# Swapped operands in the build's f32 products, and pass 3 of a graph network in the form of the other passes, with out-degrees summed by VectorE and ScalarE

**Profile.** The page is one execution under the profiler, slowest core; times in us unless marked ns, Lnnn a source line. Parts: engine busy times, 40 slices in busy tenths (PEclk is TensorE's granted clock), DMA queues, the critical chain, the costliest instruction groups (busy, mean ns, idle before and its releaser), DMA issues.

```text
span 2425.8 us, 58263 instructions
## 1 busy us (share of the span) xinstructions
PE 2056.0 (85%) x19090; PEld 1734.6 (72%) x19090; DVE 1587.7 (65%) x4597; ACT 1035.3 (43%) x2106; POOL 1060.5 (44%) x946
## 2 busy tenths in 40 slices
PE   1049778999999777899998887989999999999898
PEld 1048767888888777888888787885555555899555
DVE  6688899888888899988888888731123310143323
ACT  0036676666666677666666575640111100010111
POOL 4646777666666777766666666500000000000011
PEclk9996888666666899766668686669999999999999
DMA  4423444333333334333334242329888798877785
GB/s 115 113 47 117 127 122 135 111 111 112 112 111 110 116 114 133 113 112 112 111 112 137 87 136 87 92 85 337 271 271 271 247 306 287 272 240 212 249 282 150
DMA packets 235424, 387.22 MB, mean 160 GB/s; under 512 B 63091, under 2 KB 172170, under 8 KB 228585
## 3 DMA queue, kind: packets, MB, share of 16 engines
q1 hardware_dynamic: 202918, 352.42, 44.9%
q0 software_dynamic: 32448, 34.04, 6.9%
HBM read 299.84 MB, written 86.43 MB: 159 GB/s over the span
## 4 chain that ended last, share of the span: by engine, by line
PE 63%; DVE 19%; issue 8%; ACT 4%; DMA 2%; POOL 2%; DVEq 1%; SPq 0%; ACTq 0%; POOLq 0%
PE PS L1602 22%; PE PS L1461 14%; PE PS L1452 6%; PE PS L1473 6%; PE PS L1439 6%; PE PS L1442 4%; DVE OHW L652 3%; PE PS L1599 3%; DVE KWH L636 3%; DVE KOH L626 2%; DVE LOH L626 2%; PE PS L1547 2%; ACT pairs L1281 1%; DVE ea L589 1%; POOL G L896 1%
## 5 line engine op out<-in xcount | busy, mean ns | idle before, releaser
L896 POOL DMA_INDIRECT G<-y_dram,srcc x850 | 949.9, 1118 | 446.8 <-issue 280.2
L1252 ACT ACTIVATE pairs<-PS 128x500 fp8e4<-128x500 f32 (+1 forms) x650 | 396.6, 619 | 490.0 <-PE PS L1442 247.6
L1602 PE MATMUL PS<-ring,XB 125*128 125x500 fp8e4 (+1 forms) x2600 | 558.6, 370 | 2.3 <-DMA ring<-at_dram 2.3
L1439 PE MATMUL PS<-KOH,LOH 128*128 128x100 f16 x3125 | 443.7, 246 | 119.5 <-DVE KWH L636 71.9
L1461 PE MATMUL PS<-Y,W 125*125 125x64 f32 x2500 | 475.6, 363 | 0.0
L1461 PEld LDWEIGHTS PS<-Y,W 125*125 125x125 f32 x2500 | 455.0, 279 | 0.0
L1602 PEld LDWEIGHTS PS<-ring,XB 125*128 125x128 f16 x2600 | 255.9, 99 | 257.2 <-issue 9.3
L1439 PEld LDWEIGHTS PS<-KOH,LOH 128*128 128x128 f16 x3125 | 325.5, 128 | 146.1 <-issue 83.8
L984 POOL DMA_DIRECT2D out<-OUTS x12 | 15.9, 1324 | 833.0 <-DVE OUTS L851 778.2
L1281 ACT ACTIVATE pairs<-PS 125x1024 fp8e4<-125x1024 f32 (+1 forms) x350 | 327.1, 935 | 38.9 <-PE PS L1452 38.0
L1452 PE MATMUL PS<-ident_b,pairs 128*128 128x128 bf16 x2500 | 259.6, 261 | 96.1 <-ACT pairs L1281 93.6
(11 more groups left out here) (215 smaller groups left out, 1608.4 us busy)
## 6 DMA issues: line engine op xcount, KB each, us to landing
ring<-at_dram SPq DMA_DIRECT2D x240, 640.0 KB, 4.7
ea<-edge_attr SPq DMA_DIRECT2D x52, 1088.0 KB
at_dram<-pairs SPq DMA_DIRECT2D x50, 800.0 KB
a_dram<-pairs SPq DMA_DIRECT2D x50, 768.0 KB
ring<-a_dram SPq DMA_DIRECT2D x60, 640.0 KB, 4.4
G<-y_dram,srcc POOLq DMA_INDIRECT x850
ring<-at_dram SPq DMA_DIRECT2D x20, 320.0 KB, 2.9
a_dram<-pairs SPq DMA_DIRECT2D x50, 32.0 KB
```

The costliest lines, as they stand in the source:

```text
L896: e.indirect_dma_start(out=to, out_offset=None, in_=table, in_offset=bass.IndirectOffsetOnAxis(ap=index, axis=axis)).then_inc(s, 16)
L1252: e.activation(to, frm, ACT.Copy, scale=CSC, saturate=False).then_inc(cnt_out, 1)
L1439: ins = e.matmul(PS[:, g % 2, at], LOH[:, t, :], KOH[:, t, :], start=True, stop=True)
L1602: ins = e.matmul(sums, XB[:, PLANE[p], h, 0:P], at_unit[0:BN, s, 0:n, k, 0:BN], start=h == 0, stop=h == NB - 1)
```

**Starting point.**

| engine | busy us | share | instructions |
|---|---|---|---|
| TensorE matmul (PE) | 2056.0 | 85% | 19090 |
| TensorE weight load (PEld) | 1734.6 | 72% | 19090 |
| VectorE (DVE) | 1587.7 | 65% | 4597 |
| ScalarE (ACT) | 1035.3 | 43% | 2106 |
| GpSimd (POOL) | 1060.5 | 44% | 946 |

**Computes.**

```python
# layer 0: weighted sum over edges
h = segment_sum(sigmoid(edge_attr @ ps_w.T) * (x * cj)[src], dst) * ci
# layer 1: two SAGE convolutions (mean over in-edges), relu between
mean = segment_sum(x[src], dst) / max(in_degree, 1)
out  = mean @ W_l.T + b_l + x @ W_r.T
# layer 2: mean over in-edges and mean over out-edges
agg_in  = segment_sum(x[src], dst) / max(in_degree, 1)
agg_out = segment_sum(x[dst], src) / max(out_degree, 1)
out = x @ W_self + b_self + 0.5 * (agg_in @ W_s2d + b_s2d) + 0.5 * (agg_out @ W_d2s + b_d2s)
# layer 3: sum over in-edges, then two linear maps
out = ((segment_sum(x[src], dst) + (1 + eps) * x) @ W1 + b1) @ W2 + b2
```

**Patch.** Two parts. In the build, the f32 products of layer 0 exchange their operands: the 64 feature columns are the weights and 125 columns of W or OHW the moving operand, so the sum comes out transposed, and ScalarE copies it out and TensorE turns it by a product with the identity.

In pass 3 the features are the weights and 500 count columns the moving operand, as in the other passes; the sum goes through AGT and a weight matrix, and is scaled by 1/out-degree afterwards. The out-degrees are summed while passes 0, 1 and 2 have the counts in the ring: VectorE adds the four blocks of one unit of each group (unit 2, 3 or 4) to a running sum, ScalarE sums another (unit 0 or 1 in passes 0 and 1) with ten summing copies in two halves. A unit's slot is loaded again only after these reads.

```diff
 def odd_rows(i, h0, h1):
...
-        ins = e.matmul(PS[0:BN, 7, 320:320 + D], W[0:BN, h, :], Y[:, h, :], start=h == 0, stop=h == NB - 1)
+        ins = e.matmul(PS[0:D, 7, 320:320 + BN], Y[:, h, :], W[0:BN, h, :], start=h == 0, stop=h == NB - 1)
...
+def odd_turned(i):
+    e.wait_ge(odd_flat, i + 1)
+    need(e, odd_taken, i)
+    e.matmul(PS[0:BN, 7, 448:448 + D], wide[:, 1, :], ident_f[0:D, 0:D], start=True, stop=True).then_inc(odd_done, 1)
...
 def even_rows(i, r):
...
-        ins = e.matmul(PS[0:BN, 6, 0:D], OHW[:, t, :], G[:, t, :], start=t == 0, stop=t == BT - 1)
+        ins = e.matmul(PS[0:D, 6, 0:BN], G[:, t, :], OHW[:, t, :], start=t == 0, stop=t == BT - 1)
...
+def odd_out(i):     # ScalarE, at step 12 of the next turn
+    e.activation(wide[:, 1, :], PS[0:D, 7, 320:320 + BN], ACT.Copy).then_inc(odd_flat, 1)
...
 def fast_group(p, g, n, par, half, prev):
-    sums = group_sums(par) if p == 3 else PS[:, par, 0:n * BN]
+    sums = PS[:, par, 0:n * BN]
...
-            if p == 3:
-                for q in range(n):
-                    last = h == NB - 1 and (q % 2 == 1 or q == n - 1)
-                    ins = e.matmul(sums[:, q, :], a_unit[0:BN, s, k, q, :], XB[:, 0, h, 0:XW],
-                                   start=h == 0 and q % 2 == 0, stop=last)
-            else:
-                ins = e.matmul(sums, XB[:, PLANE[p], h, 0:P], at_unit[0:BN, s, 0:n, k, 0:BN], start=h == 0, stop=h == NB - 1)
+            moving = a_unit[0:BN, s, k, 0:n, 0:BN] if p == 3 else at_unit[0:BN, s, 0:n, k, 0:BN]
+            ins = e.matmul(sums, XB[:, PLANE[p], h, 0:P], moving, start=h == 0, stop=h == NB - 1)
...
+BY_DVE = {0: 2, 1: 3, 2: 4}
+BY_ACT = {0: 0, 1: 1}
...
+def out_counts(p, g, n, par, turn):     # VectorE, ahead of finish(p, g, n)
+    c = BY_DVE[p]
+    s = CH * par + c
+    e.wait_ge(unit_in[s], 16 * (turn + 1))
+    got = at_unit[0:BN, s, :, :, 0:BN]
+    to = od_sum[:, HC * c:HC * (c + 1), :]
+    if n == QG:
+        e.tensor_tensor(od_two[:, :, :, :], got[:, 0:2], got[:, 2:4], ALU.add).then_inc(od_step, 1)
+        e.wait_ge(od_step, od.mark())
+        e.sem_inc(red_dve, 1)
+        e.tensor_tensor(od_one[:, :, :], od_two[:, 0, :, :], od_two[:, 1, :, :], ALU.add).then_inc(od_step, 1)
...
+    e.tensor_tensor(to, to, od_one[:, :, :], ALU.add).then_inc(od_step, 1)
...
+def out_counts(p, g, n, par, turn, hs):     # ScalarE, hs is one half of the ten
...
+    for h in hs:
+        ins = e.activation(spare[:, h, 0:n, :], at_unit[0:BN, s, 0:n, h, 0:BN], ACT.Copy, saturate=False, accum_out=od_c[:, h:h + 1])
...
 def group(p, g, n, par, after, turn=None):     # ScalarE
+    if counting:
+        out_counts(p, g, n, par, turn, range(0, HC // 2))
     if p != 2:
         turned_self(p, g, n)
         if after:
             own_rows(p, g + 1, after)
+    if counting:
+        out_counts(p, g, n, par, turn, range(HC // 2, HC))
     sums_out(p, g, n, par)
...
 def load_group(p, g, n, par):     # SyncE
+    before = p - 1 if isinstance(g, int) and g < 2 else p
     for c in range(CH):
         e.wait_ge(unit_used, CH * (NGA * p + g - 2) + c + 1)
+        if BY_DVE.get(before) == c:
+            e.wait_ge(red_dve, NGA * p + g - 1)
+        if BY_ACT.get(before) == c:
+            e.wait_ge(red_act, NGA * p + g - 1)
         load_unit(p, g, n, c, par)
```

More of the change, by code:

```diff
@@ L72, with __init__, mark, enter @@
 DUP = 65536.0
+class Steps:
+    def __init__(self, base):
+        self.base, self.n = base, 0
+    def mark(self):
+        self.n += 1
+        return self.base + self.n
+    def enter(self, i, per):
+        self.start, self.per = self.base + self.n, per
+        self.base, self.n = self.start + i * per, 0
+    def leave(self, trips):
+        assert self.n == self.per, (self.n, self.per)
+        self.base, self.n = self.start + trips * self.per, 0
 class Count:
@@ L143, in build @@
         b4 = sb("b4", [P, 2], F32)
-        WO = sb("WO", [P, 2, D], F32)
+        od_act = sb("od_act", [BN, NGA, 2 * HC], F32)
+        od_two = sb("od_two", [BN, 2, HC, BN], F16)
+        RO = sb("RO", [BN, NB], F32)
         ope = sb("ope", [P, 1], F32)
@@ L158, in build @@
         degc = sb("degc", [BN, 2, NTB], F32)
+        wide = sb("wide", [D, 2, BN], F32)
         degs = sb("degs", [BN, NB, NTB], F32)
@@ L177, in build @@
         GA = sb("GA", [BN, RING, HW], F32)
-        MO = sb("MO", [BN, QG, D], F32)
+        od_one = sb("od_one", [BN, HC, BN], F16)
         RC = sb("RC", [BN, NB], F32)
@@ L247, in build @@
         g_acc = sb("g_acc", [P, HW], F32)
-        AL = sb("AL", [BN, QG, D], F32)
-        AC = sb("AC", [BN, 2, QG], F32)
         SX = sb("SX", [BN, QG, D], F32)
         TS = sb("TS", [P, 2, BN], F32)
-        TM = sb("TM", [P, 2, BN], F32)
         AGT = sb("AGT", [P, 2, QG * BN], F32)
+        od_c = sb("od_c", [BN, HC], F32)
+        spare = sb("spare", [BN, HC, QG, BN], FP8)
         PS = ctx.enter_context(nc.psum_tensor("PS", [P, 8, 512], F32))
@@ L266, in build @@
         low_i = low.bitcast(I32)
+        od_sum = pairs[0:BN, 0:2, :].rearrange("p b n -> p (b n)").bitcast(F16)[:, 0:NB * BN].rearrange("p (h c) -> p h c", c=BN)
         at_unit = ring[:, :, :].bitcast(FP8).rearrange("p s (q h c) -> p s q h c", q=QG, h=HC)
@@ L427, in _ @@
             halves = ((slice(0, D), 0), (slice(D, P), 1))
-            step(e.tensor_scalar(WA[:, 2, :], WL[:, 2, :], 0.5 / (XSC * CSC), None, ALU.mult), False)
+            for c in (2, 3):
+                step(e.tensor_scalar(WA[:, c, :], WL[:, c, :], 0.5 / (XSC * CSC), None, ALU.mult), False)
             for rows, c in halves:
-                step(e.tensor_scalar(WO[rows, c, :], WL[rows, 3, :], 0.5, None, ALU.mult), False)
                 step(e.tensor_copy(WX[rows, 3, c, :], WR[rows, 3, :]), False)
@@ L789, in _ @@
                     gs.leave(NB)
-            ot, mor, xgr, outr = Count(o_taken), Count(mo_ready), Count(xg_ready), Count(out_ready)
-            counts = (st, mvr, ot, mor, xgr, outr)
+            ot, xgr, outr = Count(o_taken), Count(xg_ready), Count(out_ready)
+            counts = (st, mvr, ot, xgr, outr)
             def group(g, n):
                 return bass.ds(QG * g, n)
-            def sums_in(g, n, par):
-                S = group_sums(par)[0:BN, 0:n, :]
-                e.wait_ge(unit_used, CH * (NGA * 3 + g + 1))
-                settled(e)
[L804 to L810, removed]
+            od = Steps(0)
+            def out_counts(p, g, n, par, turn):
+                c = BY_DVE[p]
+                s = CH * par + c
+                e.wait_ge(unit_in[s], 16 * (turn + 1))
+                settled(e)
+                got = at_unit[0:BN, s, :, :, 0:BN]
[5 more added lines that the diff above has]
+                    e.tensor_tensor(od_one[:, :, :], od_two[:, 0, :, :], od_two[:, 1, :, :], ALU.add).then_inc(od_step, 1)
+                    e.wait_ge(od_step, od.mark())
+                else:
+                    e.tensor_tensor(od_one[:, :, :], got[:, 0], got[:, 1], ALU.add).then_inc(od_step, 1)
+                    e.wait_ge(od_step, od.mark())
+                    e.sem_inc(red_dve, 1)
+                e.tensor_tensor(to, to, od_one[:, :, :], ALU.add).then_inc(od_step, 1)
+                e.wait_ge(od_step, od.mark())
             def finish(p, g, n):
@@ L824, in finish @@
                 if p == 3:
-                    mark(ot, e.tensor_tensor(z, own, add, ALU.add))
+                    step(e.tensor_tensor(z, own, add, ALU.add), False)
+                    mark(ot, e.tensor_tensor(u, agg, inv, ALU.mult))
                     step(e.tensor_tensor(z, z, HS[:, grp, :], ALU.add))
+                    step(e.tensor_tensor(z, z, u, ALU.add))
                 elif p == 4:
@@ L858, in finish, with out_degrees @@
                 mark(xgr, e.scalar_tensor_tensor(XB[:, PLANE[p + 1], grp, D:2 * D], XS[:, grp, :], XSC, hi, ALU.mult, ALU.subtract))
-            GROW = {0: (4, 0, 1, 0, 1, 0), 1: (3 + QG + 3, 1, 1, 0, 1, 0), 2: (0, 0, 1, 0, 0, 0),
-                    3: (5 + 2 + QG + 3, 1, 1, 1, 1, 0), 4: (2 + QG + 1, 1, 1, 0, 0, 1)}
+            def out_degrees():
+                e.wait_ge(red_act, 2 * NGA)
+                e.tensor_reduce(RO[:, :], od_sum[:, :, :], AX, ALU.add).then_inc(od_step, 1)
+                e.wait_ge(od_step, od.mark())
+                for k, c in BY_ACT.items():
+                    e.tensor_reduce(RO[:, HC * c:HC * (c + 1)], od_act[:, :, HC * k:HC * (k + 1)].rearrange("p u h -> p h u"),
+                                    AX, ALU.add).then_inc(od_step, 1)
+                    od.mark()
+                e.wait_ge(od_step, od.base + od.n)
+                e.tensor_scalar(RO[:, :], RO[:, :], 1.0 / CSC, 1.0, ALU.mult, ALU.max).then_inc(od_step, 1)
+                e.wait_ge(od_step, od.mark())
+                e.reciprocal(RO[:, :], RO[:, :]).then_inc(od_step, 1)
+                e.wait_ge(od_step, od.mark())
+            GROW = {0: (4, 0, 1, 1, 0), 1: (3 + QG + 3, 1, 1, 1, 0), 2: (0, 0, 1, 0, 0),
```

(160 more changed lines are left out.)

33 lines of the change are left out of this document (10 added, 23 removed).

**Forecast.** VectorE, busy 445 to 452 us of each 500, was taken as nearest to a bound in the build, TensorE as never idle in the passes; 2412 - 35 - 26 + 6 = 2357 us, 8 times in 10 between 2305 and 2410.

**Outcome.** The kernel now needs 5.4% less time.

The changed kernel takes 2290.58 us (median of 4 runs, 2287.51 to 2292.74). The kernel before, with a fourth run, takes 2423.62 us (2407.16 to 2447.64); the ratio is 0.9461, 95% interval 0.9413 to 0.951. The profiled execution has a span of 2289.0 us against 2425.8 us. The first matmul of pass 0 starts at 1518.4 us instead of 1637.5, so 119.1 us of the 136.8 us were gained in the build, and 17.7 us in the passes.

A forecast was written before the change was run, and what follows sets the result against it.

The forecast's parts named there:

- 26 us in pass 3: Pass 3: groups of 12.10 us instead of 13.56 give 18 us over 12.5 groups, the chain ending the pass 8 us.
- 6 us lost at the changes of pass: Passes 0 to 2: 6 us charged for the added sums, with little to spare in pass 1.
- the term of the build: Build: 35 us gained from exchanged f32 operands, some of about 82 us coming back as waits for gathers, added copies and turns.
- no longer records, and more streaming per record, so that more of these stretches run at full clock: Build's f32 records: expected with 64 weight and 125 moving columns, against 103 ns a record with 125 and 64.
- The bound by VectorE's waits: Build: the gain is bounded by VectorE's waits for TensorE, 78 us in 1360 us, about 82 us over the build.
- forecast 8: End of pass 3: the closing chain loses its turn of MO, late in the following group, estimated at 8 us gained.
- TensorE is never idle in the passes: Passes: the prediction said TensorE has no idle time there; no size was attached.
- the counts in passes 0 to 2: Passes 0 to 2: VectorE's additions, 2 to 5 us, and ScalarE's ten copies, some 6 us, fit into 12.10 us groups.
- The 935 ns of the estimate: Passes 0 to 2: time taken for 1024 columns, from which ScalarE's ten summing copies were put at some 6 us.
- the way to a slower kernel: Passes 0 and 1 paced by ScalarE's square root waiting for VectorE: 15 us a group, 25 groups lose 73 us.

**Why the prediction fell short.**

The forecast was 2357 us, made of 35 us gained in the build, 26 us in pass 3, and 6 us lost at the changes of pass. The direction was right, and so was the mechanism, a higher clock in the build up to the bound set by VectorE; the term of the build was far too small, and the time, 2290.58 us, lies outside the range that was given (2305 to 2410 us). The gains below are counted between the two profiled executions, and the one before took 2427.41 us, 15 us more than the 2412 us that the forecast started from.

**The main cause is TensorE's granted clock in the f32 products of the build's odd blocks.** Before, each record moved 64 columns; the clock fell to 0.50 when TensorE waited at the end of a turn and stayed there, in one turn of the profile, for 35 us of unbroken work (725 to 760 us). With 125 columns per record it returned within some 10 us, in the turn shown (0.50 from 740 to 745 us, 0.91 and then 1.00 in the next two windows), and over the 24 turns that follow each other it rose from 0.74 to 0.89. With the build's products put back to 125 weight and 64 moving columns, and the rest of the change kept, the kernel took 2433.75 us, and the kernel before beside it 2447.31 us. With those same products and the moving columns merely repeated to 128, so with more work on TensorE and the same weights, it took 2284.72 us; with that done for the odd block alone, 2286.28 us. With the exchanged products and 128 weight columns instead of 64 it took 2289.22 us, so the shorter weight load was not needed for the gain. In each of the kernels with the faster build VectorE was 95% busy, so a slightly slower TensorE would hardly show there.

**Half right: "no longer records, and more streaming per record, so that more of these stretches run at full clock".** The stretches are those of the f32 records of the build: twelve took 2.54 us at a granted clock of 0.50 and 1.32 us at 1.00. The second half is what happened. The first was slightly off: at full clock a record went from 110 to 119 ns. A reader who takes the change for a cheaper weight load would expect the opposite. The weight load did get shorter: the even block's weight-load records had a median of 189 ns with 125 weight columns and of 137 ns with 64, most of them at full clock (minimum, median and maximum stand in front in the rows):

```profile
L1473 PEld LDWEIGHTS PS<-G,OHW x1700: 187/189/333, 160.8 to 1599.3; 128*125 128x125 f32 x189
L1613 PEld LDWEIGHTS PS<-OHW,G x1700: 132/137/232, 160.0 to 1484.6; 128*64 128x64 f32 x189
```

The time of a record in a run of them did not follow the load: at full clock 110 ns with 125 weight and 64 moving columns, 113 to 115 ns with 125 and 128, 119 ns with 64 and 125. What sets it is not settled by these runs.

**The failed step: the size of the build's gain.** It was put at 35 us; the traces show 119.1 us, all but 1 us of it in two parts.
- In 24 turns 98.7 us. VectorE's waits for TensorE, 78 us in 1360 us, had been taken as the bound, 82 us for the build, and less than half of it was booked, on the guess that the rest would come back as waits for gathers and for the added copies. It didn't: the 78 us fell to 0.2 us, the wait for gathered weights fell too, from 20.1 to 7.1 us, and VectorE ended at 95% busy. Its whole idle time fell by 92 us, from 151 to 59 us, and its own work by 7 us. So the 82 us were no upper bound: the waits for TensorE came back in full, and 13 us of the waits for gathers besides.
- In the last turn and the work behind it 19.4 us (95.0 to 75.6 us). Here there is no next turn for VectorE to prepare. The odd block done in this turn took 29 us before, all at a clock of 0.50, and 18 us after, at 0.96. From the start of the last odd block, which TensorE does alone, to the first product of pass 0 it was 30.1 us before and 24.0 us after: five of its groups of 14 records in a row took 2.94 us each before and 1.65 us each after, though the group ahead of them was faster before (1.55 us, against 2.80 us). The bound by VectorE's waits put this stretch at nothing.

**Right in size: pass 3.** Forecast 26 us, measured 26.9 us: a group fell from 13.67 us, the mean of ten, to 12.10 us, which makes 18 us in the 11.5 groups of pass 3 that lie between its second group and that of pass 4, where this was measured, and the other 9 us were gained where pass 3 hands over to pass 4 (forecast 8). That the 18 us agree is in part luck: the forecast had a group of 13.56 us and counted 12.5 of them. The prediction also held that TensorE is never idle in the passes, which was not so here: TensorE was busy for 165.39 of 179.30 us of this stretch before, and for 151.56 of 152.40 us after, so half of the gain is idle time that went away.

**Partly right: the counts in passes 0 to 2.** The out-degree sums were expected to fit into groups of 12.10 us, with 6 us lost at the changes of pass. VectorE's three additions take 2.76, 0.81 and 0.81 us per group, ScalarE's ten copies 6 us, as estimated: a copy of 500 columns takes 606 ns, and one starts every 0.60 us. The 935 ns of the estimate is the mean of 300 copies of 1024 columns, 1025 ns each, and 50 of 256. Pass 0 and pass 2 lost nothing. Pass 1 lost 9.1 us, not at its end as was booked but most of it as some 0.6 us in each group: ScalarE's square root waits for VectorE's statistics (57.2 us in 13 waits from 1684 to 1844 us), the first half of the copies stands behind it, and the copy of the rows that TensorE needs (TS, 356 ns) behind that; TensorE waited for it 6.3 us in 12 waits of the same stretch. The prediction had named this chain as the way to a slower kernel, at 15 us a group; it came out at 12.73 us on average, and VectorE's additions do not appear on it. This is read from the trace; no run took the counts out of pass 1.

**What to carry to other kernels.**

Read the granted clock of a stretch beside its busy time: a TensorE that is busy without a gap at a granted clock of 0.50 can be about twice as fast without any less work (here 212 ns a record against 110 ns at 1.00). Where short f32 records stand in such a stretch, try the longer operand as the moving one, or simply repeat the moving columns; here the repetition for the odd block alone gave all of the build's gain (2286.28 us, against 2290.58 us with the exchange), without the copies and turns that the exchange needs. For the gain that a faster engine can give, take in full the waits of the engine that comes next for it, and its whole idle time as the upper bound (here 92 of 151 us came back); and look separately at the stretches in which that engine has nothing to do.

**What was not expected of the hardware.**

A full busy share does not tell the clock. In the kernel before TensorE was busy in every one of the windows from 725 to 760 us, and the clock stayed at 0.50. With 125 moving columns per record it returned within some 10 us (0.50, 0.91 and 1.00 in the windows from 740 to 755 us).

Adding work can save TensorE's time: with the products of the kernel before kept and their moving columns doubled, the odd block's 2500 records took 347.9 us, and 528.1 us without the doubling, since most of them ran at full instead of half clock (the median record, from start to end, fell from 415 to 273 ns, and the granted clock of the build rose from 0.69 to 0.90).

Left open: in the kernel before one turn had its odd block at full clock (six products in 1.32 us, against 2.54 us in the turn ahead of it), with the same 64 moving columns. The even block's products, with 64 moving columns too, ran mostly at full clock (median 273 ns from start to end). So 64 columns do not by themselves keep the clock down, and what lets it return in some stretches and not in others was not settled.
